# First layer's heads packed three to the output product, a broadcast bias, half a Fourier table and other queue orders

## The chip, the cores and the metric

The program runs on the eight cores of one Trainium2 chip, each core on one element of the batch, with no exchange between them. Each core has five engines that run their own instruction lists and wait for each other by semaphores: TensorE (PE, matrix products into the accumulators, PSUM), VectorE (DVE), ScalarE (ACT), GpSimd (POOL), and SyncE (SP), which here issues nearly all transfers. The metric is the time on the device, in microseconds, of the slowest core.

## What is computed

A row block x of 128 tokens by 512 goes through four layers. Each normalises x, adds a gated attention, normalises again and adds a gated feed-forward:

```
L0: 16 query heads on 4 key heads of width 96, keys and values from context and x; feed-forward: base product + top-2 mixture of 8 small experts
L1: linear attention with 8 heads; feed-forward: base product + bias + 0.5 * inverse Fourier transform of low-rank coefficients
L2: 32 query heads on 8 key heads of width 128, rotary; feed-forward: base + bias + top-2 experts
L3: the same shape, causal; feed-forward: base + bias + experts over a threshold
x = x + tanh(gate) * attention(norm(x));  x = x + tanh(gate') * feed(norm(x))
```

The output product of L0's attention multiplies the 16 heads' results (16 x 96 = 1536 columns) by a 1536 x 512 matrix. The Fourier part of L1 multiplies 40 rows of coefficients (masked, summed over three sets) by a constant 512 x 512 matrix whose row 2k-1 is a cosine and row 2k a sine of frequency k, and that by the encoded x.

## The kernel before

Weights arrive as tiles, in the order of the list TILES, in a ring of nine buffers (`raw`): one SP instruction each, which waits until the tile nine places ahead has been used. Queries and output weights are used in two parts for accuracy: ScalarE writes a rounded copy (`heads`, L1062, two halves a tile), VectorE or POOL writes the remainder (`tails`, L743 and L1233), and PE runs three passes for each chunk: heads by high part, tails by high part, heads by low part of the activations. Products of K, V, base weights, gates and the Fourier table are one pass in plain fp32, which takes PE about four times as long a column.

Attention goes group by group, a group being the four query heads of one key head: L0 has four groups, L2 and L3 eight each. A step of the group loop (`steps`) has this circle: scores (L470), row maxima on VectorE (L827), exponentials on ScalarE (L1101), weights `probs` on VectorE (L837), their transposes on PE (L485), the high and low copies `pt_hi` and `pt_lo`, the heads' output on PE (L502 to L507), its copies `ot_hi` on ScalarE (L1121) and `ot_lo` on VectorE (L856), and the output product (L522, L523, L527), which adds into one accumulator over all groups. For L0 `ot_hi` and `ot_lo` are 96 rows by four heads of 128 columns, and the output product of a group is 12 passes of 96 rows by 512 columns. PE's list puts the scores of the next group ahead of the output product of this one, and the products of later queries between.

The order of each engine's instructions is written out by hand, and an engine that waits holds up what stands behind it. At the start VectorE's list is: `norm_tail`, two tails of Q0, the maximum of the context rows (L957), first key columns (L820), two tails of Q1, second key columns, query columns. After L0's steps ScalarE's list is: two heads of L2 Q0, the turned columns xt of the feed-forward's norm (L1087), the gate's exponential (L1126), one more head, `weighed_out` (L1136).

A feed-forward turns the normalised rows on PE (L535), has ScalarE copy them to xt (L1087) and multiplies: gate (L561) and base (L552), or for L1 the encoder (L576), base and the coefficients `gk` (L581). `gk` is the Fourier product (L394, four passes of 40 x 512 in two pieces, with the linear attention's transposes L608 between them), halved on ScalarE (L1190). The bias of L1, L2 and L3 comes in as a product of a row of ones and the bias row into its own accumulator:

```
pe.matmul(ps[:, bias_bank(f), :], ones[0:1], bias[:, f - 1], start=True, stop=True).then_inc(f_bias, 1)
```

which VectorE then adds to x (L865).

## Time and profile before

| | us |
|---|---|
| runs | 293.57, 279.13, 279.81 (median 279.81) |
| profiled execution | 279.27 |
| its slowest core's span | 277.5 |
| spans of the cores | 274.6 to 277.5 |
| TensorE busy | 257.0 (93%) |
| VectorE busy | 201.4 (73%) |
| ScalarE busy | 155.4 (56%) |
| POOL busy | 150.2 (54%) |
| moved from HBM | 59.40 MB, 215 GB/s over the span |
| chain of waits, shares | PE 64%, POOL 11%, DVE 10%, DMA 8%, ACT 3% |

Rows of the timeline give the start and the duration of an instruction in us (of several, x2 and so on, from the first start to the last end), then engine, line of the kernel, operation, output<-input and shape; in brackets stands how long the engine was idle before and who ended that. Rows of the chain of waits give the path that ended last: of each piece only the time in which it was the last thing waited for. Numbers ahead of a row are start and duration.

### The profile page before, as it was taken

How to read it: one execution, taken by the hardware profiler on the slowest of the kernel's cores; microseconds unless marked ns; L12 is line 12 of the kernel's file. 1: busy time of each engine (PE TensorE's matmuls, PEld its weight loads, DVE VectorE, ACT ScalarE, POOL GpSimd, SP SyncE). 2: the span in 40 equal slices, each digit the busy share in tenths (PEclk: the TensorE clock that was granted, in tenths of full speed). 3: DMA queues.
4: the chain of work that ended last, by engine and by line, in shares of the span. 5: the costliest groups of instructions: out<-in, count | busy, mean ns of one | idle time of the engine just before them, and what ended most of it. 6: DMA issues, size and time to landing. Idle time of an engine off the chain costs nothing.

```text
span 277.5 us, 3589 instructions; the slowest of 8 cores (274.6 to 277.5 us)
## 1 busy us (share of the span) xinstructions
PE 257.0 (93%) x1213; PEld 186.6 (67%) x1213; DVE 201.4 (73%) x361; ACT 155.4 (56%) x349; POOL 150.2 (54%) x112
## 2 busy tenths in 40 slices
PE   2888999999799999999999997899999999999894
PEld 0567889776354476778888874555767888887651
DVE  0454698865767587788998889545779988888644
ACT  1435888341431332788888896032088888886410
POOL 0007198901020081899999499900058999949200
PEclk9999999999999999999999999979999999999999
DMA  6979999998944569996787664536986674000001
GB/s 172 307 254 327 312 326 348 334 326 280 283 158 167 175 244 276 314 346 200 265 295 260 240 255 155 200 105 194 276 295 247 213 283 161 2 0 0 2 0 38
DMA packets 11092, 59.89 MB, mean 216 GB/s; under 512 B 1633, under 2 KB 2913, under 8 KB 4802
## 3 DMA queue, kind: packets, MB, share of 16 engines
q1 hardware_dynamic: 11026, 59.53, 64.4%
q8 instruction: 10, 0.16, 0.2%
q0 software_dynamic: 48, 0.13, 0.2%
q14 instruction: 8, 0.07, 0.1%
HBM read 59.40 MB, written 0.26 MB: 215 GB/s over the span
## 4 chain that ended last, share of the span: by engine, by line
PE 64%; POOL 11%; DVE 10%; DMA 8%; ACT 3%; SPq 1%; issue 1%; DVEq 0%
POOL tails L1233 9%; DMA raw<-in_L_Q 8%; PE ps L414 7%; PE ps L552 5%; PE ps L470 5%; PE ps L527 4%; PE ps L522 4%; DVE tails L743 4%; PE ps L523 4%; PE ps L317 4%; PE ps L315 4%; PE ps L316 4%; PE ps L454 3%; PE ps L485 3%; PE ps L561 2%; POOL rows L1251 1%
## 5 line engine op out<-in xcount | busy, mean ns | idle before, releaser
L1233 POOL TENSOR_TENSOR tails<-raw,heads 128x512 fp32r<-128x512 f32 (+2 forms) x72 | 108.4, 1536 | 28.7 <-ACT heads L1062 28.5
L1062 ACT CAST heads<-raw 128x1024 fp32r<-128x1024 f32 (+2 forms) x80 | 80.2, 1034 | 11.7 <-DMA raw<-in_L_Q 11.6
L743 DVE TENSOR_TENSOR tails<-raw,heads 128x1024 fp32r<-128x1024 f32 (+2 forms) x44 | 67.0, 1529 | 3.3 <-ACT heads L1062 3.3
L1101 ACT ACTIVATE ps<-ps,negmax 128x128 f32<-128x128 f32 (+1 forms) x80 | 28.9, 361 | 28.6 <-DVE negmax L827 28.3
L414 PE MATMUL ps<-raw,ct 128*128 128x512 f32 (+1 forms) x80 | 38.2, 599 | 6.0 <-DMA raw<-in_L_K 6.0
L1251 POOL TENSOR_TENSOR rows<-rows,swapped 128x512 f32<-128x512 f32 x16 | 29.8, 1862 | 25.7 <-DVE swapped L801 25.7
L522 PE MATMUL ps<-heads,ot_hi 128*128 128x512 f32 (+1 forms) x80 | 34.5, 431 | 0.9 <-POOL tails L1233 0.5
L1239 POOL TENSOR_TENSOR rstd<-ve,minus_half 128x1 f32<-128x1 f32 x8 | 4.6, 576 | 50.0 <-DVE ve L753 40.9
L523 PE MATMUL ps<-tails,ot_hi 128*128 128x512 f32 (+1 forms) x80 | 31.4, 393 | 0.0
L850 DVE TENSOR_TENSOR pt_lo<-ps,pt_hi 128x512 fp32r<-128x512 f32 (+1 forms) x28 | 16.7, 613 | 16.6 <-ACT pt_hi L1115 16.4
L414 PEld LDWEIGHTS ps<-raw,ct 128*128 128x128 f32 x80 | 14.5, 199 | 17.8 <-issue 8.7
L315 PE MATMUL ps<-heads,xt_hi 128*128 128x512 f32 (+1 forms) x60 | 25.2, 421 | 0.0
L470 PE MATMUL ps<-ktL,qt 128*128 128x128 f32 (+1 forms) x160 | 24.9, 295 | 0.0
L470 PEld LDWEIGHTS ps<-ktL,qt 128*128 128x128 f32 (+1 forms) x160 | 22.6, 191 | 2.1 <-issue 0.5
L317 PE MATMUL ps<-heads,xt_lo 128*128 128x512 f32 (+1 forms) x60 | 23.1, 385 | 0.0
L316 PE MATMUL ps<-tails,xt_hi 128*128 128x512 f32 (+1 forms) x60 | 23.0, 383 | 0.0
L527 PE MATMUL ps<-heads,ot_lo 128*128 128x512 f32 (+1 forms) x80 | 21.5, 390 | 0.0
L522 PEld LDWEIGHTS ps<-heads,ot_hi 128*128 128x128 f32 (+1 forms) x80 | 15.1, 189 | 5.6 <-DVE tails L743 1.4
L454 PE MATMUL ps<-consts,rows 128*128 128x128 f32 (+1 forms) x104 | 16.0, 276 | 2.8 <-DVE ktL L820 2.0
L1121 ACT CAST ot_hi<-ps 128x512 fp32r<-128x512 f32 (+2 forms) x21 | 11.9, 566 | 11.8 <-PE ps L507 11.7
L1115 ACT CAST pt_hi<-ps 128x512 fp32r<-128x512 f32 (+1 forms) x28 | 14.2, 531 | 7.5 <-PE ps L485 7.5
L454 PEld LDWEIGHTS ps<-consts,rows 128*128 128x128 f32 (+1 forms) x104 | 12.0, 137 | 9.0 <-issue 4.0
(145 smaller groups left out, 443.7 us busy)
## 6 DMA issues: line engine op xcount, KB each, us to landing
raw<-in_L_O SPq DMA_DIRECT2D x20, 1024.0 KB, 6.7
raw<-in_L_Q SPq DMA_DIRECT2D x16, 1024.0 KB, 6.3
raw<-in_L_K SPq DMA_DIRECT2D x4, 1024.0 KB, 15.8
raw<-in_L_F SPq DMA_DIRECT2D x4, 1024.0 KB, 12.5
raw<-in_L_V SPq DMA_DIRECT2D x4, 1024.0 KB, 7.4
raw<-in_L_Q SPq DMA_DIRECT2D x4, 768.0 KB, 14.7
raw<-in_L_G SPq DMA_DIRECT2D x1, 1024.0 KB, 18.9
raw<-in_L_V SPq DMA_DIRECT2D x1, 768.0 KB, 12.0
```

The lines of the kernel that those rows point to most:

```text
L315: pe.matmul(dst, l_hi, r_hi, start=start, stop=False)
L316: pe.matmul(dst, l_hi, r_lo, start=False, stop=False)
L317: return pe.matmul(dst, l_lo, r_hi, start=False, stop=stop)
L414: mm = pe.matmul(dst, src[:, c], raw[:, k % RING, c * cols:(c + 1) * cols], start=c == 0, stop=c == C - 1)
L454: mm = pe.transpose(ps[0:hd, TURN_BANK, h * P:(h + 1) * P], rows[:, r % 2, h * hd:(h + 1) * hd], ident)
L470: mm = pe.matmul(ps[:, S_BANK + n, h * keys:(h + 1) * keys], q, kt[L.name][0:hd, g], start=not L.rope, stop=not L.rope or h == each - 1)
L522: pe.matmul(ps[:, Y_BANK, :], o, w_hi[:, h * D:(h + 1) * D], start=g == h == 0, stop=False)
L523: pe.matmul(ps[:, Y_BANK, :], o, w_lo[:, h * D:(h + 1) * D], start=False, stop=False)
L527: mm = pe.matmul(ps[:, Y_BANK, :], ot_lo[0:L.hd, h * P:(h + 1) * P], w_hi[:, h * D:(h + 1) * D], start=False, stop=g == L.groups - 1 and h ...
L743: v.tensor_tensor(tails[0:parts, k, cols], raw[0:parts, k, cols], heads[0:parts, s % HEADS, cols], ALU.subtract).then_inc(w_tail_v, 1)
L1062: act.copy(heads[0:parts, s % HEADS, cols], raw[0:parts, k % RING, cols]).then_inc(w_head, 1)
L1233: gp.tensor_tensor(tails[0:parts, k, piece], raw[0:parts, k, piece], heads[0:parts, s % HEADS, piece], ALU.subtract).then_inc(w_tail_p, 1)
```

## The change

Seven things are changed.

1. The output weights of L0 are packed: three chunks of 128 rows for four heads of 96. Chunk h holds head h (96 rows) and 32 rows of the fourth head. A tile is 128 x 1536 and not 128 x 2048, its heads and tails 128 x 768 a half and not 96 x 1024, and an output product nine passes and not twelve. For this `ot_hi` and `ot_lo` are written in four instructions each: one of 96 x 384, and three of 32 x 128 that move rows of the fourth head to partitions 96 to 127.
2. The Fourier table keeps half of its columns; its rows are sorted into even and odd frequencies. Each piece of the product is two passes of 40 x 256; ScalarE halves the even part (`gk_even`), and VectorE writes the two halves of `gk` as even part plus and minus half of the odd.
3. The bias is loaded broadcast to all 128 partitions, 128 x 1536, behind tile 16 (L3 K0) and not as one row among the small loads; VectorE adds it from there. The three bias products go.
4. SP issues tiles 4 and 5 ahead of the three small loads of gates, threshold and positions.
5. VectorE copies each key ahead of what stood before it, and moves a tail and the wait for the gates' tanh (`tanh_done`).
6. ScalarE computes the tanh behind the first exponentials and moves the heads of L2 Q0 behind the gate's exponential, those of L2 Q1 together.
7. POOL makes its first two tails ahead of the positions.

The order of instructions moves in three places. VectorE at the start, with ktL the keys, tails the remainders of a query tile and k_negmax the maximum of the context rows; before:

```order
L743 TENSOR_TENSOR tails<-raw,heads 128x768 x2
L957 TENSOR_REDUCE k_negmax<-ctx_rows 128x1
L820 COPY ktL_65<-ps 96x4x128
L743 TENSOR_TENSOR tails<-raw,heads 128x768 x2
L820 COPY ktL_65<-ps 96x4x128
```

and changed:

```order
L738 TENSOR_TENSOR tails<-raw,heads 128x768 x2
L815 COPY ktL_65<-ps 96x4x128
L969 TENSOR_REDUCE k_negmax<-ctx_rows 128x1
L815 COPY ktL_65<-ps 96x4x128
L738 TENSOR_TENSOR tails<-raw,heads 128x768 x2
```

Both key copies moved up by one place. ScalarE at the end of L0's groups and in its feed-forward, with heads the rounded weights, xt the turned rows and turned_w the experts' weights; before:

```order
L1121 CAST ot_hi<-ps 96x512
L1062 CAST heads<-raw 128x1024 x2
L1087 COPY xt<-ps 128x256 x2
L1126 ACTIVATE gt<-logits,gt 128x8
L1062 CAST heads<-raw 128x1024
L1136 ACTIVATE turned_w<-ps 64x128
```

and changed:

```order
L1134 CAST ot_hi<-ps 96x384
L1136 CAST ot_hi<-ps 32x128 x3
L1099 COPY xt<-ps 128x256 x2
L1144 ACTIVATE gt<-logits,gt 128x8
L1074 CAST heads<-raw 128x1024 x2
L1154 ACTIVATE turned_w<-ps 64x128
```

The two heads of the next layer's first tile stand behind the feed-forward's copies and its gate, and ot_hi has four instructions. PE in L1, from the second piece of the Fourier product to the encoder; before:

```order
L394 MATMUL ps<-raw,ws 40x512 x2
L535 MATMUL ps<-consts,xn 128x128 x4
L543 MATMUL ps<-bias,ones 128x512
L576 MATMUL ps<-xt,enc 40x128 x4
L552 MATMUL ps<-raw,xt 128x512 x4
```

and changed:

```order
L395 MATMUL ps<-raw,ws 40x256 x2
L539 MATMUL ps<-consts,xn 128x128 x4
L574 MATMUL ps<-xt,enc 40x128 x4
L550 MATMUL ps<-raw,xt 128x512 x4
```

The bias product is gone from between the transposes and the encoder.

The diff, cut to its core:

```diff
     if layer == "L0" and kind == "O":
-        return 96, TILE
+        return P, (GH - 1) * D
+    if kind == "G":
+        return P, TILE // 2
...
             tiles(3, 4)
+            tiles(4, 6)
             sp.dma_start(gates[:], inp["gates"].broadcast_to([P, 8])).then_inc(gates_in, 16)
             sp.dma_start(bthr[:], inp["b_thr"].broadcast_to([P, 1])).then_inc(gates_in, 16)
             sp.dma_start(pos_i[:], inp["pos"]).then_inc(pos_in, 16)
-            tiles(4, 6)
...
-            sp.dma_start(bias[:].rearrange("p f d -> p (f d)"), inp["bias"]).then_inc(bias_in, 16)
...
-            tiles(11, 26)
+            tiles(11, 17)
+            sp.dma_start(bias[:].rearrange("p f d -> p (f d)"), inp["bias"].broadcast_to([P, 3 * D])).then_inc(bias_in, 16)
+            tiles(17, 26)
...
-                        mm = pe.matmul(ps[0:L1_RANK, bank, :], ws[:, c], raw[:, k % RING, c * D:(c + 1) * D],
-                                       start=c == 0, stop=c == C - 1)
+                        odd = c // 2
+                        mm = pe.matmul(ps[0:L1_RANK, bank, odd * D // 2:(odd + 1) * D // 2], ws[:, c],
+                                       raw[:, k % RING, c * D // 2:(c + 1) * D // 2], start=c % 2 == 0, stop=c % 2 == 1)
...
-                for h in range(GH):
+                chunks = GH if L.rope else GH - 1
+                for h in range(chunks):
...
-            base_bias(1)
...
+                    if L is L0:
+                        v.tensor_tensor(ot_lo[0:96, 0:3 * P], ps[0:96, O_BANK, 0:3 * P], ot_hi[0:96, 0:3 * P], ALU.subtract)
+                        for third in range(3):
+                            cols = slice(third * P, (third + 1) * P)
+                            ins = v.tensor_tensor(ot_lo[96:P, cols], ps[32 * third:32 * (third + 1), O_BANK, 3 * P:],
+                                                  ot_hi[96:P, cols], ALU.subtract)
+                        ins.then_inc(o_lo, 1)
+                        continue
...
-                v.wait_ge(f_bias, f)
-                noted(v.scalar_tensor_tensor(out=x[:], in0=ps[:, bias_bank(f), :], scalar=tg[:, 2 * f + 1:2 * f + 2], in1=x[:],
+                if f == 1:
+                    v.wait_ge(bias_in, 16)
+                noted(v.scalar_tensor_tensor(out=x[:], in0=bias[:, f - 1], scalar=tg[:, 2 * f + 1:2 * f + 2], in1=x[:],
...
+            def fourier_halves():
+
+                v.wait_ge(gk_halved, 1)
+                odd = ps[0:L1_RANK, bank_of(ITEM["L1", "G", 0]), D // 2:D]
+                v.scalar_tensor_tensor(out=gk[:, 0:D // 2], in0=odd, scalar=0.5, in1=gk_even[:], op0=ALU.mult, op1=ALU.add)
+                v.scalar_tensor_tensor(out=gk[:, D // 2:D], in0=odd, scalar=-0.5, in1=gk_even[:], op0=ALU.mult,
+                                       op1=ALU.add).then_inc(gk_done, 1)
...
+            columns(("L0", "K", 0))
             v.wait_ge(rows_in, 16)
             v.tensor_reduce(k_negmax[:], ctx_rows[:], X_AXIS, ALU.max, negate=True).then_inc(key_max, 1)
-            columns(("L0", "K", 0))
+            columns(("L0", "k", 0))
             split_tails(2)
-            columns(("L0", "k", 0))
             columns(("L0", "Q", 0))
...
+                    if L is L0:
+                        act.copy(ot_hi[0:96, 0:3 * P], ps[0:96, O_BANK, 0:3 * P])
+                        for third in range(3):
+                            ins = act.copy(ot_hi[96:P, third * P:(third + 1) * P], ps[32 * third:32 * (third + 1), O_BANK, 3 * P:])
+                        ins.then_inc(o_hi, 1)
+                        continue
...
-            split_heads(2)
             norm_head("F0")
             gate_exps(0)
-            split_heads(1)
+            split_heads(2)
             weighed_out(0)
...
-            act.mul(gk[:], ps[0:L1_RANK, bank_of(ITEM["L1", "G", 0]), :], 0.5).then_inc(gk_done, 1)
+            act.mul(gk_even[:], ps[0:L1_RANK, bank_of(ITEM["L1", "G", 0]), 0:D // 2], 0.5).then_inc(gk_halved, 1)
...
             norm_rstd("A0")
+            split_tails(2)
             positions()
-            split_tails(2)
```

## Rows read from the trace of the kernel before

**Rows 1.** Cores: span and mean granted TensorE clock, the slowest core.
```profile
core 2: 277.5 us, clock 0.993
```

**Rows 2.** Timeline, start: us, duration, engine, line, operation, [idle before <-releaser].
```profile
16.67 0.69 DVE L957 TENSOR_REDUCE k_negmax<-ctx_rows 128x1 f32<-128x512 f32 x1 [1.59 <-DMA ctx_rows<-in_ctx]
17.27 0.68 DVE L820 COPY ktL<-ps 96x512 f32<-96x512 f32 x1
...
18.65 1.56 ACT L1062 CAST heads<-raw 128x768 fp32r<-128x768 f32 x2 [3.60 <-DMA raw<-in_L_Q]
...
20.12 0.48 ACT L1072 ACTIVATE rows<-ps 128x384 f32<-128x384 f32 x1
...
21.26 0.68 DVE L820 COPY ktL<-ps 96x512 f32<-96x512 f32 x1
...
22.08 0.61 PE L454 MATMUL ps<-consts,rows 128*96 128x128 f32 x4 [0.79 <-DVE ktL L820]
```

**Rows 3.** Timeline of VectorE, ScalarE and TensorE, groups of the first layer.
```profile
34.74 3.15 DVE L743 TENSOR_TENSOR tails<-raw,heads 96x1024 fp32r<-96x1024 f32 x2
...
46.32 0.69 DVE L856 TENSOR_TENSOR ot_lo<-ps,ot_hi 96x512 fp32r<-96x512 f32 x1 [0.51 <-ACT ot_hi L1121]
...
50.41 0.69 DVE L837 TENSOR_TENSOR probs<-ps,rsums 128x512 f32<-128x512 f32 x1
...
58.32 0.69 DVE L837 TENSOR_TENSOR probs<-ps,rsums 128x512 f32<-128x512 f32 x1
...
45.71 0.58 ACT L1121 CAST ot_hi<-ps 96x512 fp32r<-96x512 f32 x1
...
50.89 1.04 PE L485 MATMUL ps<-consts,probs 128*128 128x128 f32 x8
...
59.38 1.04 PE L485 MATMUL ps<-consts,probs 128*128 128x128 f32 x8
```

**Rows 4.** Chain of waits in order of time: start us, us, what.
```profile
48.83 0.92 PE ps L527 x4
...
58.71 10.03 DMA raw<-in_L_Q
...
68.76 1.99 ACT heads L1062 x2
...
71.16 1.08 PE ps L561 x8
...
83.08 1.84 PE ps L394 x4
...
87.93 1.05 PE ps L543 x2
88.98 1.00 PE ps L576 x8
...
180.42 1.05 PE ps L543 x2
```

**Rows 5.** Timeline of TensorE and VectorE at the feed-forwards.
```profile
68.71 0.60 PE L535 MATMUL ps<-consts,xn 128*128 128x128 f32 x4
...
83.55 0.69 DVE L990 TENSOR_TENSOR attended<-ps,rden 128x512 f32<-128x512 f32 x1
...
267.00 0.66 PE L535 MATMUL ps<-consts,xn 128*128 128x128 f32 x4 [0.32 <-DVE xn L765]
```

**Rows 6.** Timeline of VectorE and ScalarE, short operations.
```profile
64.55 0.41 DVE L800 TENSOR_TENSOR swapped<-ps,ropeL 128x256 f32<-128x256 f32 x1
64.88 0.41 DVE L801 TENSOR_TENSOR swapped<-ps,ropeL 128x256 f32<-128x256 f32 x1
...
75.88 0.27 ACT L1136 ACTIVATE turned_w<-ps 64x128 f32<-64x128 f32 x1 [1.90 <-PE ps L567]
```

**Rows 7.** Windows: stretch, us, busy of each engine, PEclk, DMA share, GB/s.
```profile
56.00:63.00 7.00, 7.00 (x38) 5.25 (x37) 3.72 (x8) 3.28 (x11) 0.00 (x0) 1.00 0.99 329
180.00:186.00 6.00, 6.00 (x19) 3.66 (x18) 2.89 (x14) 2.60 (x5) 0.00 (x0) 0.72 0.43 142
```

More of the change, by code:

```diff
@@ L179, in build @@
         enc, gk, et = new("enc", [P, C, L1_RANK]), new("gk", [L1_RANK, D]), new("et", [L1_RANK, P])
-        bias = new("bias", [1, 3, D])
+        gk_even = new("gk_even", [L1_RANK, D // 2])
+        bias = new("bias", [P, 3, D])
         FF = []
@@ L515, in out_proj @@
                 each = GH // len(shares(L, g))
-                for h in range(GH):
+                chunks = GH if L.rope else GH - 1
+                for h in range(chunks):
                     if h % each == 0:
                         pe.wait_ge(o_hi, G + 1 + h // each)
-                    if h % 2 == 0:
-                        wait_half(tile, h // 2)
-                    o = ot_hi[0:L.hd, h * P:(h + 1) * P]
+                    if h == 0:
+                        wait_half(tile, 0)
+                    elif h == chunks // 2:
+                        wait_half(tile, 1)
+                    o = ot_hi[:, h * P:(h + 1) * P]
                     pe.matmul(ps[:, Y_BANK, :], o, w_hi[:, h * D:(h + 1) * D], start=g == h == 0, stop=False)
                     pe.matmul(ps[:, Y_BANK, :], o, w_lo[:, h * D:(h + 1) * D], start=False, stop=False)
-                for h in range(GH):
+                for h in range(chunks):
                     if h % each == 0:
                         pe.wait_ge(o_lo, G + 1 + h // each)
-                    mm = pe.matmul(ps[:, Y_BANK, :], ot_lo[0:L.hd, h * P:(h + 1) * P], w_hi[:, h * D:(h + 1) * D], start=False,
-                                   stop=g == L.groups - 1 and h == GH - 1)
+                    mm = pe.matmul(ps[:, Y_BANK, :], ot_lo[:, h * P:(h + 1) * P], w_hi[:, h * D:(h + 1) * D], start=False,
+                                   stop=g == L.groups - 1 and h == chunks - 1)
                 mm.then_inc(y_mm, 1)
@@ L537, in norm_turn @@
                         mm.then_inc(ln_t, 1)
-            def base_bias(f):
-                if f == 1:
-                    pe.wait_ge(bias_in, 16)
-                pe.wait_ge(filled, 1)
-                pe.matmul(ps[:, bias_bank(f), :], ones[0:1], bias[:, f - 1], start=True, stop=True).then_inc(f_bias, 1)
             def base(f):
@@ L1169, in _ @@
             act.copy(key_turned[:].rearrange("p c t -> p (c t)"), ps[:, NORM_BANK, :]).then_inc(key_cols, 1)
-            act.wait_ge(gates_in, 32)
-            act.activation(tg[:], gates[:], ACT.Tanh).then_inc(tanh_done, 1)
-            act.mul(minus_bthr[:], bthr[:], -1.0).then_inc(tanh_done, 1)
             exps(L0, 0)
@@ L1177, in _ @@
             act.copy(ident_r[:], ident).then_inc(ident_done, 1)
+            act.wait_ge(gates_in, 32)
+            act.activation(tg[:], gates[:], ACT.Tanh).then_inc(tanh_done, 1)
+            act.mul(minus_bthr[:], bthr[:], -1.0).then_inc(tanh_done, 1)
             steps(L0, 1)
-            split_heads(2)
             norm_head("F0")
             gate_exps(0)
-            split_heads(1)
+            split_heads(2)
             weighed_out(0)
@@ L1307, in _ @@
             assert tails_done[0] == 2 * len(P_TAILS)
+EVEN_ROWS = [0, D - 1] + [r for k in range(2, D // 2, 2) for r in (2 * k - 1, 2 * k)]
+FOURIER_ROWS = EVEN_ROWS + [r for r in range(D) if r not in set(EVEN_ROWS)]
 def shape_constants():
@@ L1334, in shape_constants @@
         four[2 * k] = np.sqrt(2.0 / n) * np.sin(2 * np.pi * k * t / n)
-    fourier = four.astype(f).reshape(C, P, n).transpose(1, 0, 2).reshape(1, P, C * n)
+    fourier = four.astype(f)[FOURIER_ROWS, 0:n // 2].reshape(C, P, n // 2).transpose(1, 0, 2).reshape(1, P, C * n // 2)
     causal = np.where(np.arange(P)[None, :] <= np.arange(P)[:, None], 0.0, MASKED).astype(f)
@@ L1360 @@
     shared["L0_K"], shared["L0_V"] = by_chunks(a["L0_xattn_Wk"].T, 1), by_chunks(a["L0_xattn_Wv"].T, 1)
-    shared["L0_O"] = _np.pad(by_heads(a["L0_xattn_Wo"].T, 4, 96), ((0, 0), (0, P - 96), (0, 0)))
+    by_head = a["L0_xattn_Wo"].T.reshape(4, GH, 96, D)
+    last = by_head[:, GH - 1].reshape(4, GH - 1, P - 96, D)
+    shared["L0_O"] = _np.concatenate([by_head[:, :GH - 1], last], 2).transpose(0, 2, 1, 3).reshape(4, P, -1)
     shared["L2_Q"] = by_chunks(a["L2_xattn_Wq"], 8)
@@ L1377 @@
         shared[f"F{f}_b"] = a[lb].transpose(0, 2, 1).reshape(-1, D)
-    rows = lambda w: w.reshape(3, C, P, -1).transpose(2, 1, 0, 3)
+    rows = lambda w: w.reshape(3, D, -1)[:, FOURIER_ROWS].reshape(3, C, P, -1).transpose(2, 1, 0, 3)
     shared["F1_coef"] = _np.concatenate([rows(a["L1_ffn_coefs0"]), rows(a["L1_ffn_coefs1"])], 3)
```

18 lines of the change are left out of this document (7 added, 11 removed).

## Prediction

> **What bounds the kernel now.** I read the cores first: the slowest of the eight spans 277.5 us at a mean granted clock of 0.993 [rows 1]. The profiled execution took 279.27 us, 1.8 us more than its slowest span, and the median of the runs is 279.81 us; I sum against 279.27. A measurement of this kernel tells about 2% (5.6 us) from no change. Then I read the chain of waits: TensorE (PE) carries most of it, so what counts is where PE waits and what it no longer has to do. Everything that the change touches lies before 98 us, except two products near the two last feed-forwards. Four places matter.
>
> At the start PE waits for VectorE and ScalarE [rows 2]. VectorE copies the first keys (ktL, 17.27) only behind the maximum of the context rows, for which it waited 1.59 us until 16.67, and the second (21.26) behind the tails of the second query tile, whose load ends ScalarE's wait at 18.65. So PE turns the first queries at 22.08, though their rows were written from 20.12 to 20.60.
>
> In the four groups of the first layer PE is busy. In the first the way to the next weights leads over VectorE's tails, 3.15 us for two of 96x1024; in the second and third the weights are there shortly before PE wants them: the second half at 51.10 (50.41 and 0.69), where PE has its eight transposes from 50.89 and the second four half a microsecond on; in the third at 59.01, 0.4 ahead of PE's 59.38 [rows 3].
>
> Then ScalarE, in program order, waits for the tile L2 Q0 (issued 58.71, landing 10.03 later) and makes its heads for 1.99 us, while the columns of the first feed-forward, turned on PE from 68.71, lie behind it. PE takes them up at 71.16 [rows 4, 5].
>
> From 83.08 PE runs the Fourier product in two pieces of 1.84 us, the bias product of 1.05 us and the encoder at 88.98 [rows 4].
>
> **Part 1, the start.** The first copy of keys now stands ahead of the maximum, the second ahead of the tails. So the first copy is done ahead of 16.67, the transposes of the second keys and the value product behind them come at least 0.7 earlier, and PE, which was idle from 21.29, is free by 20.6. The second copy then no longer waits for the load. What is late next is ScalarE's query rows, 20.60, unchanged because they stay behind the load that lands at 18.65. PE goes on at 20.65 and not 22.08 [rows 2]: **1.4 us**. The third query tile no longer queues behind three tiny transfers, which can only help. The bounds are 1.0 (half of the later waits come back) and 1.9 (PE-bound, with the load earlier by 0.5).
> The tanh of the gates moves behind the first exponentials and positions behind POOL's first tails. Their readers are the residual after the last group and the rotation before it, tens of microseconds later: nothing. If that cover were gone, the tanh would cost some 0.3 us.
>
> **Part 2, the groups.** An output product has 12 passes, now 9. Four passes take 0.92 us [rows 4], so three save 0.69 a group, 2.8 us in all, if PE stays the bound. Against this stands the split copy: ot_hi was one copy (0.58), ot_lo one subtraction (0.69, its successor 0.6 behind) [rows 3]. Now each is one of 384 columns and three of 32x128. On VectorE two operations of 256 columns start 0.33 apart, a little over half of the 0.6 of 512 columns, so I take 0.2 for 128 columns and 0.47 for 384; for ScalarE, whose 64x128 lasts 0.27 in all, 0.2 and 0.39 [rows 6]. That gives ot_hi 1.0 (+0.4) and ot_lo 1.07 (+0.5), 0.9 in a row on the way to the next softmax. The tails shrink by a quarter, 0.4 for each of 1.57, and the heads with them.
> Group by group: first, VectorE's path is shorter by two tails (0.8) and one (0.3) and longer by 0.5, so 0.6 of the 0.69 is kept. Second, ScalarE is free 0.4 earlier (shorter heads), so the second half of the weights comes 0.1 later while PE comes 0.69 earlier; PE had about 0.3 in hand for the second four, and I keep 0.3. Third, no tail and no earlier head helps: 0.9 later, against 0.4 in hand for the first four and somewhat more for the second, leaves 0.15. Fourth, a filler product of 1.9 us covers the copies: 0.69. The sum is **1.7 us**, bounds 2.8 (all PE) and below nothing (first rivals).
>
> **Part 3, the first feed-forward.** ScalarE no longer waits there: the two heads move behind the gate's exponential. PE's transposes start 68.71, ScalarE's copies follow about 0.5 behind and take 0.6, and PE meanwhile turns the L2 keys until 69.6; so the gate product starts at about 69.65 and not 71.16 [rows 4, 5]: **1.5 us**. The tail on VectorE moves to after the gate and makes its residual some 0.35 late; what follows it is the key exponential, which PE wants only behind a value product of 3.6 us, so I count nothing, and 0.35 as a bound. The wait moves with the heads: now weighed_out and so the expert product are queued behind the load. All of this happens 3.1 us earlier, at some 68.5 for the heads. The load: four output tiles are 256 KB smaller and the Fourier table 512 KB, 1.57 MB, which at the 329 GB/s of that stretch [rows 7] is 4.8 us earlier, and the bias, 786 KB in front of it, 2.4 us later. So it lands at 68.7 - 2.4 = 66.3, 2.2 us before it is wanted.
>
> **Part 4, the second layer's feed-forward.** The first piece of the Fourier product was longer than VectorE's work beside it: attended is ready at 84.24 [rows 5], PE went on at 84.92 (83.08 and 1.84). Now the piece ends at 84.0 and PE waits till 84.3, 0.6 saved. The second piece then ends before the normalised rows are there; these are ready 1.3 us behind the residual, so PE turns them at 86.35 and not 87.34 (0.59 ahead of 87.93), 1.0 in all. The bias product (1.05) covered ScalarE's copies of the turned rows, which end 1.15 behind the start of the transposes: the encoder starts at 87.55 and not 88.98 [rows 4]: **1.4 us**, of 2.9 us of removed PE work. VectorE adds two operations of 40x256 (0.33 each) and the bias sum comes earlier; both lie under the 4.6 us of encoder and base product. Bounds 1.0 and 1.8.
>
> **Part 5, the last two biases.** At 180.42 the bias product again covered the copies; without it the gate product can start on the first half about 0.8 earlier [rows 4]: **0.8 us**, bounds 0.4 and 1.05. Before the last feed-forward it stood in an idle stretch (PE still waits 0.32 for VectorE behind it, 267.00) [rows 5]: nothing.
>
> Sum: 1.4 + 1.7 + 1.5 + 1.4 + 0.8 = 6.8, and 279.27 - 6.8 = **272.5 us**. Between 98 us and the end the chain runs over PE, VectorE and POOL work that follows PE's own steps, no fixed time, so I carry all of it through.
>
> **A rule against this change.** By the rows, a 128-column piece costs 0.2 when it follows another. The Trainium skill, "VectorE: DVE Perf Modes", section on the TRN2 errata, says that each instruction has a fixed cost besides its columns, so many small tiles pay it many times. Its figures give 0.25 us for a 128-column piece out of PSUM on either engine and an estimate of 1.3 us added a group, for a total of 273.5 us.
>
> **Rivals.** (a) *The split copies eat the groups' gain.* Each small piece costs its whole duration, 0.27 on ScalarE and up to the 0.41 of 256 columns on VectorE [rows 6]. Then 1.8 are added a group and not 0.9, and the first three groups lose 0.6, 0.9 and 0.9, the last 0.1: 275.0 us. For it speaks that each step waits for the whole before; against it, that rows overlap when nothing lies between them. Chance 0.14.
> (b) *The clock falls once more.* PE's mean granted clock was 0.72 from 180 to 186 of its full 2.4 GHz, so a good half of that stretch was at 1.2 GHz; 0.28 of 6 us is 1.7 us lost [rows 7]. Without the bias products PE idles more before both last feed-forwards; one more such spell gives 272.5 + 1.7 = 274.2 us. Against it speaks that the mean over the whole span is 0.993 [rows 1], so one such spell is all that there was. Chance 0.12.
> (c) *The load is not hidden.* If reading one row of HBM 128 times takes 8 us, L2 Q0 lands near 72 and the expert product waits some 3 us: 275.5 us. It costs nothing below about 5 us. For it speaks that the loads are backed up there; against it, that its rows are long, 6 KB. Chance 0.07.
> (d) *Slower.* A copy that shifts partitions costs as much as a whole one, 0.58 on ScalarE and 0.69 on VectorE [rows 3]. That is 2.7 us more a group than I took: the first group loses 1.5 (VectorE's part), the second and third 2.7 each, the last 1.7, 8.5 in all, and the kernel takes 281.0 us. It decides from about 2.1 us more a group, a pair of pieces at 1.1 us; nothing in the trace shifts partitions, so nothing excludes it. Chance 0.05.
> (e) *The query rows come too late again*, and the start's gain is lost to a later load: 273.9 us. Chance 0.07.
>
> **Numbers.** My forecast has 0.55. The range runs from 269.8 (all upper bounds but a fallen clock) to 276.2, which takes in (a), (b), (c) and (e), each by itself. More than 2% faster means under 274.2: the forecast with nine tenths of its chance, half of (b) and (e) and a little of (a), 0.62. Slower by over 2% needs (d) and more: 0.03. The rest, 0.35, lies within.
>
> **What would show it.** PE's transposes of Q0 at about 20.7; three small ot_hi copies about 0.2 apart; weights waited for by at most 0.6 in groups two and three; the gate product of the first feed-forward about 0.9 behind its transposes, with no DMA wait of ScalarE ahead of it; the encoder some 6.0 us earlier than 88.98. Wrong: small pieces 0.3 apart or more, a wait of weighed_out for the load, low-clock stretches at both ends on the slowest core.

## The result, and the profile after

The change took 293.64 us in the median of six runs (292.87 to 295.49), against 279.13 and 279.81 of the kernel before: a ratio of 1.052, 95% interval 1.048 to 1.056. That is not the change's. In the same session as these six runs the kernel before took 294.69, 294.78 and 294.99 us, and the change's median is 0.4% under the middle one of these: whichever of the two kernels runs, some executions leave pairs of cores at a lower granted TensorE clock, and one such pair sets the time. The rows of the profiled execution (292.92 us) show it; first the cores:

```profile
core 0: 274.2 us, clock 1.000
core 1: 272.6 us, clock 0.997
core 2: 290.8 us, clock 0.894
core 3: 291.0 us, clock 0.895
core 4: 272.9 us, clock 0.998
core 5: 274.5 us, clock 0.994
core 6: 290.6 us, clock 0.894
core 7: 291.1 us, clock 0.895
```

Four cores have a mean clock of 0.894 or 0.895, and end 16 to 18.5 us after the other four. Where: stretches of core 2, then one of core 4 (the column with the clock is the third from the end):

```profile
90.00:92.00 2.00, 2.00 (x6) 0.64 (x4) 0.73 (x1) 0.56 (x1) 0.00 (x0) 1.00 0.34 143
92.00:94.00 2.00, 2.00 (x5) 0.78 (x5) 0.75 (x2) 0.00 (x0) 0.00 (x0) 0.83 0.39 74
94.00:96.00 2.00, 2.00 (x8) 1.03 (x8) 1.44 (x6) 0.17 (x1) 0.38 (x1) 0.81 0.88 283
120.00:160.00 40.00, 40.00 (x186) 34.35 (x185) 31.45 (x44) 31.16 (x70) 30.85 (x21) 0.81 0.72 221
...
252.00:256.00 4.00, 4.00 (x24) 3.47 (x23) 2.77 (x6) 3.44 (x5) 4.00 (x5) 0.98 0.02 4
```

```profile
120.00:160.00 40.00, 39.42 (x213) 32.72 (x212) 35.16 (x53) 34.08 (x76) 36.00 (x23) 1.00 0.75 257
```

The clock falls from 1.00 to 0.81 at 92 us, between the two levels of 1.2 and 2.4 GHz, and is back at 1.00 after 252 us. From 120 to 160 core 2 issues 186 matmuls where core 4 issues 213. So I compare kernels by cores with a mean clock of 0.99 or more ("at full clock"), whose spans can be read as those of [rows 1]: 272.6 to 274.5 us after, 274.6 to 277.5 before. The Trainium skill ("TensorE: Matmul & The Clock Gate", the note on the peak-current limiter) tells of such a third value, 13/16 of 2.4 GHz, taken by a whole die.
On core 4, at 0.999 before and 0.998 after, the span fell by 2.0 us (274.9 to 272.9), not by 6.8. The chain of waits of core 4 before (start, length, what):

```profile
57.78 10.12 DMA raw<-in_L_Q
67.93 1.99 ACT heads L1062 x2
70.34 1.08 PE ps L561 x8
...
88.16 1.00 PE ps L576 x8
...
180.66 1.12 PE ps L561 x8
...
265.43 1.18 PE ps L561 x8
```

and after:

```profile
55.30 0.55 DVE ot_lo L852
56.78 0.70 DVE negmax L822
...
69.33 0.66 PE ps L539 x4
70.42 0.98 PE ps L559 x8
...
86.66 1.07 PE ps L574 x8
...
178.45 1.17 PE ps L559 x8
...
263.41 1.18 PE ps L559 x8
```

At the first gate product (L561 before, L559 after) nothing is won, 70.34 and 70.42; at the encoder 1.5; at the third feed-forward's gate product 2.2; at the last one 2.0. What was won ahead of 70 us was spent in the groups, where VectorE's ot_lo (the low part of the heads' output), the maxima and the probabilities are now in the chain. The timeline of core 4 in its third group (start, length, engine, line, tiles, count, and in brackets the idle time ahead and what ended it):

```profile
53.79 1.89 PE L471 MATMUL ps<-ktL,qt 96*128 96x256 f32 x8
...
53.99 0.47 ACT L1134 CAST ot_hi<-ps 96x384 fp32r<-96x384 f32 x1 [1.67 <-PE ps L508]
54.48 0.79 ACT L1136 CAST ot_hi<-ps 32x128 fp32r<-32x128 f32 x3
55.30 0.55 DVE L852 TENSOR_TENSOR ot_lo<-ps,ot_hi 96x384 fp32r<-96x384 f32 x1 [1.39 <-ACT ot_hi L1136]
...
55.86 0.89 DVE L855 TENSOR_TENSOR ot_lo<-ps,ot_hi 32x128 fp32r<-32x128 f32 x3
...
56.78 1.29 DVE L822 TENSOR_REDUCE negmax<-ps 128x2 f32<-128x512 f32 x2
...
56.88 0.89 PE L531 MATMUL ps<-heads,ot_lo 128*128 128x512 f32 x3
...
58.86 0.69 DVE L832 TENSOR_TENSOR probs<-ps,rsums 128x512 f32<-128x512 f32 x1
...
59.60 0.66 PE L486 MATMUL ps<-consts,probs 128*128 128x128 f32 x4 [0.97 <-DVE probs L832]
```

ot_hi takes 1.28 us (53.99 to 55.27), its three small pieces 0.79 of it; ot_lo, for which VectorE idles 1.39, takes 1.48 until the maxima start at 56.78. Before, they were 0.58 and about 0.6 to 0.69 [rows 3]. PE finishes its three passes and two of the next projection by 58.63 and waits 0.97 for the probabilities. The nine passes are done sooner and PE stands still.

A table over cores 0, 1, 4 and 5, all at full clock in both profiles: us between PE's own milestones. The groups run from transpose to transpose of the first probabilities, the last one to the transposes of the first feed-forward. F2 is the third feed-forward.

| stretch | before | after | predicted gain |
|---|---|---|---|
| transposes of Q0 start at | 21.55, 21.37, 21.14, 21.08 | 22.00, 20.08, 20.61, 20.80 | 1.4 |
| first group (core 4) | 9.41 | 9.62 | 0.6 |
| second | 9.22 | 9.84 | 0.3 |
| third | 8.48 | 9.36 | 0.15 |
| last | 9.34 | 9.73 | 0.69 |
| transposes to first gate product | 1.71, 0.93, 2.55, 2.19 | 0.99 each | 1.5 |
| gate product to encoder | 17.75 (core 4: 17.74) | 16.34 | 1.4 |
| F2: transposes to gate product | 1.58 | 0.94 | 0.8 |

The second group took 10.68 us on core 5 and not 9.84: there ScalarE waited 0.74 for the output tile.

### The profile page after: what moved, and what is told of

Its sections match the earlier page's. It is cut to its first block, busy times and chain, and to the rows that moved or that the text cites. A ratio compares the mean times of both kernels' runs of the same rounds, so it can differ in the third digit from the quotient of the medians.

```text
span 291.1 us, 3577 instructions; the slowest of 8 cores (272.6 to 291.1 us)
## 1 busy us (share of the span) xinstructions
PE 270.9 (93%) x1195; PEld 200.6 (69%) x1195; DVE 201.1 (69%) x374; ACT 157.2 (54%) x361; POOL 140.0 (48%) x112
## 4 chain that ended last, share of the span: by engine, by line
PE 77%; DVE 12%; ACT 4%; POOL 3%; DMA 2%; issue 2%; SPq 0%; POOLq 0%; DVEq 0%
PE ps L415 13%; PE ps L471 5%; PE ps L550 5%; PE ps L526 5%; PE ps L316 5%; PE ps L315 5%; PE ps L314 5%; PE ps L531 5%; PE ps L527 5%; PE ps L455 4%; PE ps L486 4%; DVE tails L738 3%; POOL tails L1250 2%; PE ps L503 2%; DMA x<-in_x 2%; PE ps L508 2%
## 5 line engine op out<-in xcount | busy, mean ns | idle before, releaser
L1250 POOL TENSOR_TENSOR tails<-raw,heads 128x512 fp32r<-128x512 f32 (+1 forms) x72 | 104.0, 1474 | 58.3 <-ACT heads L1074 58.1
L1074 ACT CAST heads<-raw 128x1024 fp32r<-128x1024 f32 (+1 forms) x80 | 78.2, 1011 | 1.1 <-DMA raw<-in_L_Q 1.1
L738 DVE TENSOR_TENSOR tails<-raw,heads 128x1024 fp32r<-128x1024 f32 (+1 forms) x44 | 60.6, 1382 | 2.4 <-ACT heads L1074 2.4
L526 PE MATMUL ps<-heads,ot_hi 128*128 128x512 f32 x76 | 34.6, 456 | 0.6 <-POOL tails L1250 0.5
L527 PE MATMUL ps<-tails,ot_hi 128*128 128x512 f32 x76 | 31.8, 418 | 0.0
L531 PE MATMUL ps<-heads,ot_lo 128*128 128x512 f32 x76 | 22.6, 420 | 0.2 <-DVE ot_lo L855 0.2
L822 DVE TENSOR_REDUCE negmax<-ps 128x4 f32<-128x512 f32 (+2 forms) x28 | 16.5, 609 | 4.2 <-PE ps L471 3.9
L486 PE MATMUL ps<-consts,probs 128*128 128x128 f32 x96 | 16.1, 295 | 3.4 <-DVE probs L832 3.2
L526 PEld LDWEIGHTS ps<-heads,ot_hi 128*128 128x128 f32 x76 | 15.8, 207 | 5.0 <-POOL tails L1250 1.0
L832 DVE TENSOR_TENSOR probs<-ps,rsums 128x512 f32<-128x512 f32 (+1 forms) x28 | 17.2, 615 | 1.0
```

Of the source, the lines that this page charges most:

```text
L526: pe.matmul(ps[:, Y_BANK, :], o, w_hi[:, h * D:(h + 1) * D], start=g == h == 0, stop=False)
L527: pe.matmul(ps[:, Y_BANK, :], o, w_lo[:, h * D:(h + 1) * D], start=False, stop=False)
L531: mm = pe.matmul(ps[:, Y_BANK, :], ot_lo[:, h * P:(h + 1) * P], w_hi[:, h * D:(h + 1) * D], start=False, stop=g == L.groups - 1 and h == c ...
L738: v.tensor_tensor(tails[0:parts, k, cols], raw[0:parts, k, cols], heads[0:parts, s % HEADS, cols], ALU.subtract).then_inc(w_tail_v, 1)
L1074: act.copy(heads[0:parts, s % HEADS, cols], raw[0:parts, k % RING, cols]).then_inc(w_head, 1)
L1250: gp.tensor_tensor(tails[0:parts, k, piece], raw[0:parts, k, piece], heads[0:parts, s % HEADS, piece], ALU.subtract).then_inc(w_tail_p, 1)
```

## The experiments

Each kernel was timed in alternation with the kernel before on the same chip. Chip 9 shows short spells of a lower clock on one die; on chips 11 and 13 nearly every execution had cores at 0.89. "Median at full clock" is over all cores of all runs with a mean clock of 0.99 or more.

**Theory A**: on the way from ScalarE over VectorE to the next softmax each small piece costs its whole duration, so the packing lengthens groups that VectorE bounds; and the 293 us are a clock that either kernel meets. Each expectation names its own theory A and its rivals. "Part 1" is item 1 of the change, the packing, in e2 and e10; the parts 1 to 3 of e9 are those of the prediction: start, groups and first feed-forward.

**e1**, the change again. 

> The changed kernel once more, beside the kernel before on the same chip. Theory A (the 293 us of the change are not its own: a limit on TensorE's clock that either kernel meets): both kernels again show cores at a mean granted clock near 0.89 with spans near 291, or neither does, and cores at a clock of 0.99 or more span 272 to 274.9 us with the change against 274.6 to 277.5 before. Theory B (the change itself brings the lower clock): the kernel before runs at 0.99 on all cores and near 279.5 us, the change at 0.89 and near 293 us.

Chip 9: 280.5 us against 281.82. Median at full clock 273.75 against 274.8. Neither kernel had a core near 0.89. Theory A; the change is 0.5% ahead, less than the 2% that tell a change from none.

**e2**, the packing undone:

```diff
     if layer == "L0" and kind == "O":
-        return P, (GH - 1) * D
+        return 96, TILE
-                chunks = GH if L.rope else GH - 1
+                chunks = GH
-                    if L is L0:
-                        act.copy(ot_hi[0:96, 0:3 * P], ps[0:96, O_BANK, 0:3 * P])
...
                     act.copy(ot_hi[0:L.hd, cols], ps[0:L.hd, bank, cols]).then_inc(o_hi, 1)
```

> The change with part 1 undone: one copy and one subtraction of 96x512 a group, 12 output passes. Theory A (the small pieces of 32x128 cost 0.79 and 0.89 us a group on the way from ScalarE over VectorE to the next softmax): from the transposes of the first probabilities to those of the last group it takes again 27.1 us and not 28.8, the first feed-forward's transposes come 2.1 us earlier, and the cores at full clock end 2 us earlier, at 271.5 for 273.5. Rival (the groups grew for another reason: tails of shorter tiles, or the second half of the weights wanted after two passes and not four): at most 0.5 of the 2.1 comes back, or the load of L2 Q0, as large as before again, lands late and takes it.

278.6 us against 280.5 of e1 and 281.82 before. Median at full clock 272.2, 1.5 less than e1, where 2 were expected. On core 5 the groups take 9.41, 9.21, 8.77 and 9.33 (36.7 us to the feed-forward; 38.55 in the change, 36.45 before). The same place in its timeline (the third group), where everything is one copy and one subtraction:

```profile
53.18 0.58 ACT L1125 CAST ot_hi<-ps 96x512 fp32r<-96x512 f32 x1 [1.67 <-PE ps L508]
53.79 0.69 DVE L851 TENSOR_TENSOR ot_lo<-ps,ot_hi 96x512 fp32r<-96x512 f32 x1 [0.43 <-ACT ot_hi L1125]
54.40 1.27 DVE L822 TENSOR_REDUCE negmax<-ps 128x2 f32<-128x512 f32 x2
```

From the start of ot_hi to the maxima 1.22 us, and 2.79 in the change. The load, as large as before, hid: the gate product came 0.94 behind its transposes. Theory A: the packing is the part that loses.

**e10**, the converse: the kernel before with the packing alone. 

> The kernel before with part 1 alone, the heads' outputs packed. Theory A: its groups take 28.8 us and not 27.1 from the first probabilities to those of the fourth, and cores at full clock end about 2 us later than before, 277.0 against 275.0, or less later where the wait for L2 Q0 behind the groups absorbs it (up to 1.6 us on three cores in four). Rival (the packing costs only together with the new orders): within 0.5 us of before. The prediction's term: 1.7 us earlier.

Chip 9: 283.22 us against 280.96, slower by 0.8%; median at full clock 275.9 against 274.65. The groups take 9.62, 9.84, 9.35 and 9.72 (core 4), as in the change, so the growth is the packing's and needs none of the new orders. But only 1.25 of the 2.1 us arrive at the end. PE's first feed-forward transposes start at 69.95 on core 4 and its gate product at 70.94: two us later than before, they no longer find ScalarE waiting for L2 Q0 (0.99 between the two on each of the four cores), and the wait behind the groups absorbed part of their growth.

**e3**, one move on VectorE in the change:

```diff
+                    if L is L0 and g + 1 < L.groups:
+                        row_max(L, g + 1, slice(0, 1))   # first half of the scores
                     heads_tail(L, g)
```

> The change with one move on VectorE: in the first layer the maximum of the first half of the next group's scores is taken ahead of ot_lo, in the 1.4 us that VectorE waits for ot_hi. Theory A (VectorE's row of ot_lo, two maxima and then the softmax sets the groups): the first half's probabilities come 0.6 to 1.3 us earlier in each of three groups, PE's waits of 1.14 and 0.97 us ahead of the transposes go, and the cores at full clock end 1.5 to 2.5 us earlier. Rival (PE's own work or the weights set the groups): under 0.5 us.

279.4 us; median at full clock 272.3, 1.4 less than e1. Only the third group shrank (9.62, 9.84, 8.38, 9.86). In the second the rows of core 4 say why:

```profile
45.00 0.69 DVE L822 TENSOR_REDUCE negmax<-ps 128x2 f32<-128x512 f32 x1 [0.66 <-PE ps L471]
...
45.61 0.54 DVE L852 TENSOR_TENSOR ot_lo<-ps,ot_hi 96x384 fp32r<-96x384 f32 x1
...
47.09 0.69 DVE L822 TENSOR_REDUCE negmax<-ps 128x2 f32<-128x512 f32 x1
...
47.81 1.69 DVE L738 TENSOR_TENSOR tails<-raw,heads 128x768 fp32r<-128x768 f32 x1
...
49.61 0.69 DVE L832 TENSOR_TENSOR probs<-ps,rsums 128x512 f32<-128x512 f32 x1
```

The maximum came early (45.00), but a tail of 1.69 us stands between the second maximum and the probabilities. Half right.

**e5**, and that tail behind pt_lo:

```diff
-                    if L.rope or g:
+                    if L.rope:
                         split_tails(min(owed, 1))
```

> The change with the first maximum ahead of ot_lo, as before, and in the first layer the tail that stood between the second maximum and the first probabilities (1.26 to 1.69 us) behind the subtractions of pt_lo. Theory A (VectorE's row between ot_hi and the probabilities sets the groups): the second group's first probabilities come 1.0 us earlier too, PE's interval between the transposes of the first and second groups' probabilities falls from 9.8 to 8.8 us, and the cores at full clock end 1 us earlier than with the maximum alone (272.3). Rival (the tail moved is the one whose weights PE waits for next): the second half of the output weights is late, and PE waits as long at the output product: no gain.

Chip 11: 291.95 us against 294.9. Median at full clock 272.0 against 275.1, at 0.89 289.1 against 292.2: 3.1 less at either clock. Groups 9.38, 8.75, 8.20, 9.86 (core 0). The second group gave the 1.0 expected; against e3, measured on another chip, the whole moved by 0.6 relative to before. No weights came late on any of the eight cores.

**e6**, the same moves with the heads apart. 

> The same two moves on VectorE with the heads' outputs apart again (12 passes, one copy and one subtraction of 96x512). Theory A: PE's work of a group, 0.7 us more than packed, now sets the groups, 8.3 to 8.6 us each, so it ends within 1 us of the packed one with the same moves, and 1 us or more ahead of 272 us, the heads apart without the moves. Rival (with short copies VectorE's order does not matter): as the heads apart without them.

292.76 us; median at full clock 271.8, at 0.89 290.2. Against e5 the medians are 0.2 us lower at full clock and 1.1 higher at 0.89; the gain over e2, 0.7 of what stood against before on each chip, is less than the 1 expected. The groups do not take the 8.3 to 8.6 us each that were expected: where nothing came late they take 9.38, 9.15, 8.49 and 9.52 (core 5), 36.5 us to the feed-forward against 36.2 in e5. On four of the eight cores the second group took 9.84 to 11.09. Core 2 had the longest:

```profile
45.10 1.04 ACT L1068 CAST heads<-raw 96x1024 fp32r<-96x1024 f32 x1 [2.23 <-DMA raw<-in_L_O]
```

ScalarE waited 2.23 us for the group's output tile, and ot_hi stands behind its heads. In the profiled executions of the kernels with tiles of 1024 KB (before, e2, e4, e6, e8, e9) ScalarE stood waiting for this tile on 21 of 48 cores, for 0.19 to 2.23 us; in those with the packed tiles of 768 KB it did on 1 of 88, core 5 of the change. Pairs that differ in the packing alone say the same: 5 of 8 cores in e2 and 1 of 24 in the change with e1 and f1, 5 of 8 in e6 and none of 8 in e5. So the packing has a second effect that the sum left out: the tile comes in time.

**e7 and its repeats e11, f2**: e5 with a semaphore for each piece, so that PE starts a chunk while the next piece is copied:

```diff
                         for third in range(3):
                             ins = act.copy(ot_hi[96:P, ...], ps[32 * third:..., O_BANK, 3 * P:])
-                        ins.then_inc(o_hi, 1)
+                            ins.then_inc(o_hi_piece, 1)
```

> The packed kernel with both moves, and PE told of each small piece of ot_hi and of ot_lo by itself, so that the output product of one chunk starts while the next piece is copied. Theory A (in the last group nothing hides the pieces): the last group ends 0.5 to 1.0 us earlier, the others hardly. Rival (the last group waits for its weights or for the sum at its end): nothing.

291.53 us; median at full clock 271.0, at 0.89 288.8. The groups take 8.97, 8.45, 8.54 and 9.93 (core 4): 35.9 us to the feed-forward, 0.6 less than before and 2.7 less than the change. It is not the last group that gained, as I expected, but the first (0.4) and second (0.3), of which the third gave 0.3 back; at 0.89, where most cores are, it is 0.3 us ahead of e5. Its third group, on core 5:

```profile
52.88 0.69 DVE L830 TENSOR_REDUCE negmax<-ps 128x2 f32<-128x512 f32 x1
...
53.49 0.54 DVE L860 TENSOR_TENSOR ot_lo<-ps,ot_hi 96x384 fp32r<-96x384 f32 x1
...
55.00 0.69 DVE L830 TENSOR_REDUCE negmax<-ps 128x2 f32<-128x512 f32 x1
...
55.92 0.69 DVE L840 TENSOR_TENSOR probs<-ps,rsums 128x512 f32<-128x512 f32 x1
...
56.67 0.66 PE L487 MATMUL ps<-consts,probs 128*128 128x128 f32 x4
```

PE's wait of 0.97 ahead of the first four transposes is gone (no bracket at 56.67); ahead of the second four 0.40 is left. 

> The kernel with both moves on VectorE and the pieces told one by one, again, as the control of the next one and beside the kernel before. Cores at full clock end near 271.0 and those at 0.89 near 288.8. Of its cores 9 in 12 were at the lower clock, of the kernel before 3 in 8 on the same chip. Theory A (the share goes by the kernel): again clearly more cores than of the kernel before. Rival (it goes by chance and chip): no clear difference.

Chip 9: 278.13 us against 280.96, 1.0% faster; full clock 271.4 against 274.65. It is ahead of the kernel before on all three chips (f2 below for chip 13); against the change it is ahead on chip 13, 292.61 and 293.83, and on chip 9 by what each gains on the kernel before at full clock, 3.25 and 1.05 us.

**e8**, the heads-apart kernel with the start undone. 

> The heads-apart kernel with the start as before: tiles 4 and 5 behind the small transfers, the first copy of keys behind the maximum of the context rows, the second behind the tails. Theory A (the start's gain was read from one core's wait): the transposes of the first queries come 0.3 to 0.5 us later in the mean over the cores, and the kernel is 0.3 to 0.5 us slower than the heads-apart one. The prediction's term: 1.4 us later and slower. Rival: no difference, all of it jitter of the first loads.

293.0 us; median at full clock 272.75, 2.35 under the kernel before of its session, where e2 was 2.6 under: 0.25 us for the start, of 1.4 predicted. Two sessions, so all it says is that the term is far under 1.4.

**e4**, the kernel before with the moves around its first feed-forward:

```diff
             steps(L0, 1)
-            split_heads(2)
             norm_head("F0")
             gate_exps(0)
-            split_heads(1)
+            split_heads(2)
```

> The kernel before with the moves around its first feed-forward alone: both heads of L2 Q0 behind the gate's exponential on ScalarE, the heads of L2 Q1 together, one tail on VectorE behind the copy of keys. Theory A (the wait for that load stood ahead of the columns of the feed-forward): the gate product starts 0.95 us behind the transposes on every core, where before it was 0.93, 1.71, 2.19 and 2.55 on cores 1, 0, 5 and 4; so cores gain 0 to 1.6 us, the slow ones most, and the slowest span falls by 1 to 1.5 us. Rival (the load, 768 KB later than in the change, now holds weighed_out and so the expert product): the gain is under 0.5 us.

280.79 us against 281.82; median at full clock 274.4 against 274.8. The gate product stands 0.93 us behind its transposes on cores 4 to 7. The median over cores is 0.4 us less and the median time 1.0, the low end of what theory A expected. The wait was that of the slow cores by the profile before, where it was 0 to 1.6 us; that this gave the 1.0 is argued and not shown.

**e9**, the change with the prediction's parts 1 to 3 undone (tanh and positions stay moved). 

> The change with parts 1 to 3 undone, so the kernel before with the half Fourier table and the broadcast bias. Theory A (these terms of the sum held: 1.4 us ahead of the encoder, 0.7 ahead of the gate product of the third feed-forward): from the gate product of the first feed-forward to the encoder 16.34 us and not 17.75, and cores at full clock end 2.1 us earlier than before (275.0). Rival (the 768 KB of bias, loaded ahead of L2 Q0, delay that tile by 2.4 us and ScalarE's wait ahead of the first feed-forward's columns grows by that): the gate product starts up to 4.9 us behind its transposes, and all of the gain goes.

Chip 9: 280.17 us against 280.96; median at full clock 273.6 against 274.65. From the gate product to the encoder it is 16.34 us on cores 4 to 6, as expected, and 18.04 on core 7, whose granted clock was 0.68 from 74 to 78 us; but the gate product starts 3.20, 0.93, 2.22 and 3.01 us behind its transposes (cores 4 to 7; before 2.55, 2.19 on 4 and 5). Both were right in part: the terms hold, and the bias in front of L2 Q0 makes ScalarE wait longer for that load. About half of the expected 2.1 us arrived. Without part 3 of the prediction the broadcast bias costs part of its own gain.

**f1**, on the clock. 

> The change once more beside the kernel before, for the share of cores at a mean clock near 0.89. Theory A (the share goes by the kernel, as the change's PE is idle less before 92 us): on a chip that has such spells, the change has clearly more of these cores than before (75% against 38%). Rival (chip and chance): shares alike within 15 points, or no such core in either. At full clock 273.6 against 274.9 in the median either way.

Chip 13: 293.83 us against 295.19. Full clock 273.1 against 275.2, at 0.89 290.8 against 292.05. Below 0.95 were 28 of 40 cores of the change and 30 of 56 of the kernel before. One pair is enough for 293 us, and each of the seven runs of the kernel before had one. The shares, 70% and 54%, come in pairs and differ by 16 points: no more than a hint. 

> The kernel with both moves and the pieces one by one, as the control of the pause. At full clock 271.0 to 271.4; at the lower clock 288.8. Theory A: a share of cores at the lower clock no smaller than the change's. Rival: the same share as before.

292.61 us, 271.5 and 289.05, and 32 of 40 cores at the lower clock.

**e12, f3**, a pause of PE where the clock falls:

```diff
-            project(("L3", "K", 0), range(0, 2))
             norm_turn("A2")
-            project(("L3", "K", 0), range(2, 4))
+            project(("L3", "K", 0))
```

> The same with one move on PE: the first half of the product of L3's first keys, 1.9 us, stands behind the transposes of the second layer's last norm and no longer ahead of them, so that PE pauses for some 2 us where the granted clock fell to 0.81 in every core seen so far (0.4 to 1.0 us into what follows the base product). Theory A (the lower clock follows an unbroken dense stretch there): far fewer cores fall, and the kernel ends near 275 us, 2 us for the pause included. Rival (the fall comes from the chip as a whole, before or whatever PE does there): as many cores at 0.89, falling at the same place or a little later, and the kernel 1 to 2 us slower.

On chip 9 no core was at 0.89, so it told nothing of that: 279.21 us, full clock 272.5, 1.1 more than its control e11. So it ran again: 

> The same with PE's pause of 2 us at the point where the clock fell. At full clock 272.5, as measured. Theory A (it follows an unbroken dense stretch at that place): far fewer cores at the lower clock than its control. Rival: as many, falling at the same place or later; 1 us slower than its control.

Chip 13: 292.92 us, 22 of 32 cores low, 273.0 and 289.7. PE's timeline and the clock of core 2:

```profile
85.36 3.70 PE L558 MATMUL ps<-raw,xt 128*128 128x512 f32 x8
88.99 1.12 PE L587 MATMUL ps<-gk,et 40*128 40x512 f32 x2
91.49 0.75 PE L547 MATMUL ps<-consts,xn 128*128 128x128 f32 x4 [1.38 <-DVE xn L767]
```

```profile
88.00:90.00 2.00, 2.00 (x5) 0.48 (x3) 0.00 (x0) 0.00 (x0) 0.00 (x0) 1.00 0.00 0
90.00:92.00 2.00, 0.62 (x5) 0.51 (x5) 1.81 (x4) 0.00 (x0) 0.00 (x0) 0.88 1.00 274
```

It falls all the same, between 90 and 92 us, and PE's pause runs from 90.11 to 91.49. The rival holds: a pause of 1.4 us there does not keep the fall off. What sets it is open.

## Why the prediction was wrong

**The time (272.5).** It stood on a clock of 0.993 on every core [rows 1]. The three times that I had were 293.57, 279.13 and 279.81, and the first went unread; by its size it was this spell. The step that failed is the base of the sum: the time before was taken as 279.27 with nothing lost to the clock, and 16 to 18 us were lost, by either kernel. Measured beside the kernel before, the gain is 1.3 us (e1) and 1.4 (f1), 0.5%; by the medians at full clock 1.05 and 2.1, and 2.0 on core 4. Of 6.8 us between a sixth and a third came. (The upper bounds that the prediction lists add up to 9.05 and give 270.2 and not 269.8; nothing hangs on it.)

**Start, 1.4.** It was read from core 2, the slowest, where ScalarE's load came late [rows 2]; there the transposes started at 22.08, on cores 0, 1, 4 and 5 at 21.1 to 21.5 already. The mean gain over these is 0.4, 0.3 from e8, under my bound of 1.0. The mechanism fits, and the size is wrong by taking one core's wait for all; cores of one execution differ there by as much as the gain (22.00 on core 0 after, 20.08 on core 1).

**Groups, 1.7.** Lost 2.1 on core 4. The term mis-sized is the small piece: taken as 0.2, measured 0.26 on ScalarE and 0.29 on VectorE, so ot_hi and ot_lo grew by 0.7 and 0.8 and not by 0.4 and 0.5. By an estimate from the figures of the Trainium skill ("VectorE: DVE Perf Modes", TRN2 errata) a piece was 0.25 and the growth 1.3 us a group; the trace is near, with 0.26, 0.29 and 1.5. The size explains at most 0.6 a group, 2.4 of the 3.8 us between 1.7 won and 2.1 lost.

The other step that failed is how it was added up: that PE sets the groups, and that the chain's lateness comes off PE's saved 0.69. The circle from the transposes over ot_hi, ot_lo, maxima and probabilities back to the transposes does not contain the output product, so once the probabilities end last the 0.69 is worth nothing and turns into idle time (0.97 at 59.60). By the prediction's own figures for the third group, 0.9 later against 0.4 in hand, that group grows by 0.5 and does not shrink by 0.15. The 0.4 was misread as well. The row at 58.32 [rows 3] is the second half of the probabilities; the first, on the same core 2, was:

```profile
57.41 0.69 DVE L837 TENSOR_TENSOR probs<-ps,rsums 128x512 f32<-128x512 f32 x1
```

It was ready at 58.10, 1.3 ahead of PE's 59.38, and the second at 59.01, some 0.8 ahead of PE's second four transposes. The way from ot_hi to the maxima grew by 1.57 us (1.22 in e2, 2.79 in the change); less 0.8 in hand that is 0.8 longer, and the group grew by 0.88. In the second group a tail of 1.26 us on VectorE stood on the same way (e5 took it off), and in the last the filler product of 1.9 us did not cover the copies: ot_hi ended at 64.78, and VectorE's ot_lo stood ahead of its residual and norm.

This is the mechanism of rival (a), not its price: (a) counted 1.8 a group, more than came, and yet lost only 0.8 in the groups net, as it was added up the same way. Rival (d), shifted copies at 0.58, is excluded by the 0.26.

**First feed-forward, 1.5.** 0.99 us to the gate product and no wait of ScalarE: the mechanism holds on each of the four cores. Worth 1.6 on core 4, 1.2, 0.7 and nothing on 5, 0 and 1, where the load had come in time. Rival (c) did not come: with all parts together L2 Q0 hid; in e9, without part 3, it did not on cores 4, 6 and 7.

**Second layer, 1.4.** 1.41 on each of the four cores. **F2's bias, 0.8.** 0.64 on each of the four. **F3's, nothing.** -0.2 on core 4.

**Rival (b)**, one more spell at the low clock (0.12, 274.2), named the right resource and the wrong spell: 160 us at 0.81, for 16 to 18 us, and the kernel before has it too. **Rival (e)**: most of the start's gain did not come, as it said; that the query rows were late again is not shown. Of what I wrote would show it, the encoder came 1.5 us earlier on core 4 and not 6.0, the small pieces 0.26 to 0.29 apart, near the "0.3 or more" that I had named as wrong.

## What to carry to other kernels

Before crediting a removed matmul, follow the step's serial way through the other engines: work cut from PE is worth something only where PE ends last, and a chain's lateness is set against PE's time as the larger of the two, not subtracted from what PE saves. Small copies that replace one large copy cost a full instruction each on that way. Where an engine idles for its operand, put a ready operation there (the maximum ahead of ot_lo), and take away what stands between the last wait and the result (the tail); only with both did the packed groups (36.2 us) get ahead of those with the heads apart (36.5). A smaller tile can also be worth something by when it lands. Read a wait on several cores before pricing it, and ask of every outlier among the times whether it belongs to the kernel.

## What the runs showed of the hardware

A 32x128 piece that shifts partitions from 0, 32 or 64 to 96 took 0.255 us on ScalarE and 0.286 on VectorE in the mean; 96x384 took 0.475 and 0.552, and 96x512 in the kernel before 0.582 and 0.684. A straight line through the two unshifted sizes gives, as an estimate, 0.26 and 0.29 for 128 columns, so the shift itself costs nothing that shows. A third as wide, a piece costs half.

The spell at 0.81 takes pairs of cores. On 42 of the 44 profiled cores that met it, it starts at 89.5 to 94 us and lasts 160 us; on cores 2 and 3 of e6 it starts between 176 and 178 us and is not over at 270. Its start moves with the kernel's work: 89.5 to 90.1 us in e7, 92.2 to 92.4 in the change, whose groups take 2.7 us more. By the medians at either clock it costs 16.7 to 18.4 us, and three executions (before, the change, e6) took 306 to 311 us, with cores at a mean of 0.82.

In e4 core 4 waited 2.23 us for an output tile, and PE idled 1.70 for ot_hi. Behind that its clock fell to the lower level for part of a stretch:

```profile
44.00:48.00 4.00, 2.30 (x11) 1.65 (x10) 1.16 (x2) 2.15 (x4) 1.03 (x1) 1.00 1.02 350
48.00:52.00 4.00, 4.00 (x16) 3.14 (x14) 3.93 (x8) 2.64 (x9) 4.00 (x4) 0.66 1.00 360
```

That group took 12.8 us (40.42 to 53.21) where core 5 took 9.2; the core ended at 278.4, the next of its die at 275.2. A fall behind a wait is not the rule: on core 7 of e9 the clock was 0.68 from 74 to 78 us behind an idle time of 1.98, on core 4 of e9 it stayed at 1.00 behind one of 2.17, and on core 2 of e6, with ScalarE's same wait of 2.23 and PE idle for 1.68, it stayed at 1.00 and the group took 11.09.
